# The last stage of a two-layer graph network: the shift moves to GpSimd, the store issues to SyncE

## The diff under test

The shift is made by GpSimd in two instructions, a subtraction from zero once the moments are there and a multiplication once the reciprocal is there. It stands behind the difference of a block and is that of two blocks earlier. VectorE's shift goes away. The stores are issued by SyncE: behind the loads of block b stands the store of block b-7 (the first seven loads have none, and the last seven stores follow at the end). ScalarE issues none.

```diff
@@ -17,6 +17,7 @@
 NT = NPAD + EB
 LT = L + P
 RING = 4
+STORED = 7
 AHEAD = 3
 FILL = 8
 EARLY = NB // RING * RING - RING
@@ -248,8 +249,8 @@
         n_mm, n_sq, n_hd = (sem(n) for n in ("n_mm", "n_sq", "n_hd"))
         n_xin, n_hout = sem_ring("n_xin"), sem_ring("n_hout")
         f_in, f_out = sem_ring("f_in"), sem_ring("f_out")
-        f_diff, f_sum, f_stats, f_var, f_sd, f_recip, f_scale, f_done, f_clip, f_first = (
-            sem(n) for n in ("f_diff", "f_sum", "f_stats", "f_var", "f_sd", "f_recip", "f_scale", "f_done", "f_clip", "f_first"))
+        f_diff, f_sum, f_stats, f_var, f_sd, f_recip, f_minus, f_scale, f_done, f_clip, f_first = (
+            sem(n) for n in ("f_diff", "f_sum", "f_stats", "f_var", "f_sd", "f_recip", "f_minus", "f_scale", "f_done", "f_clip", "f_first"))
         block = ctx.enter_context(nc.Block())
 
         @block.sync
@@ -400,7 +401,17 @@
                     sp.wait_ge(f_first, done(b - RING))
                     load_h(b, r)
                 sp.dma_start(fa[:, r, :].rearrange("p (c d) -> p c d", c=CH), ax2_rows[:, ds(b * CH, CH), :]).then_inc(f_in[r], 16)
-            over(sp, NB, load)
+                if not (isinstance(b, int) and b < STORED):
+                    store_out(*last_of(b, r, k, STORED)[0:2])
+
+            def store_out(b, r):
+                hold(f_done, done(b))
+                sp.dma_start(out_rows[:, ds(b * CH, CH), :], fo[:, r, :].rearrange("p (c d) -> p c d", c=CH)).then_inc(f_out[r], 16)
+            over(sp, NB, load, peel=2)
+            for b in range(NB - STORED, NB):
+                store_out(b, b % RING)
+            for r in range(RING):
+                sp.wait_ge(f_out[r], 16 * turns(r))
 
         @block.gpsimd
         def _(pool):
@@ -475,7 +486,18 @@
                 pool.wait_ge(f_in[r], 32 * (k + 1))
                 after(pool, f_clip, done(b - 2))
                 nc.gpsimd.tensor_tensor(fv[:, r % 2, :], fa[:, r, :], fh[:, r, :], ALU.subtract).then_inc(f_diff, 1)
+                if not (isinstance(b, int) and b < 2):
+                    shift(b - 2, (r - 2) % RING)
+
+            def shift(b, r):
+                pool.wait_ge(f_var, done(b))
+                nc.gpsimd.tensor_tensor(fscale[:, r, 2, :], zero[:, 0:CH], fmv[:, r, :, 0], ALU.subtract).then_inc(f_minus, 1)
+                pool.wait_ge(f_recip, done(b))
+                pool.wait_ge(f_minus, done(b))
+                nc.gpsimd.tensor_tensor(fscale[:, r, 2, :], fscale[:, r, 2, :], fscale[:, r, 1, :], ALU.mult).then_inc(f_scale, 1)
             over(pool, NB, difference)
+            for b in (NB - 2, NB - 1):
+                shift(b, b % RING)
 
         @block.scalar
         def _(act):
@@ -597,24 +619,14 @@
                                                scale=fscale[:, r, 1, c:c + 1], bias=fscale[:, r, 2, c:c + 1])
                 ins.then_inc(f_done, 1)
 
-            def store_out(b, r):
-                act.wait_ge(f_done, done(b))
-                act.dma_start(out_rows[:, ds(b * CH, CH), :], fo[:, r, :].rearrange("p (c d) -> p c d", c=CH)).then_inc(f_out[r], 16)
-
             def last(b, r, k):
                 peeled = b if isinstance(b, int) else NB
                 act.wait_ge(f_var, done(b))
                 nc.scalar.activation(fscale[:, r, 0, :], fmv[:, r, :, 1], ACT.Sqrt, bias=eps[:, 0:1]).then_inc(f_sd, 1)
                 if peeled >= 1:
                     result(b - 1, (r - 1) % RING, k if r else k - 1)
-                if peeled >= 2:
-                    store_out(b - 2, (r - 2) % RING)
-            over(act, NB, last, peel=2)
+            over(act, NB, last)
             result(NB - 1, (NB - 1) % RING, (NB - 1) // RING)
-            for b in (NB - 2, NB - 1):
-                store_out(b, b % RING)
-            for r in range(RING):
-                act.wait_ge(f_out[r], 16 * ((NB - r + RING - 1) // RING))
 
         @block.vector
         def _(dve):
@@ -885,11 +897,6 @@
                 dve.wait_ge(f_sd, done(b))
                 v.reciprocal(fscale[:, r, 1, :], fscale[:, r, 0, :]).then_inc(f_recip, 1)
 
-            def shift(b, r):
-                dve.wait_ge(f_recip, done(b))
-                v.scalar_tensor_tensor(out=fscale[:, r, 2, :], in0=fmv[:, r, :, 0], scalar=-1.0, in1=fscale[:, r, 1, :],
-                                       op0=ALU.mult, op1=ALU.mult).then_inc(f_scale, 1)
-
             def last(b, r, k):
 
                 peeled = b if isinstance(b, int) else NB
@@ -904,15 +911,11 @@
                     inverse(b - 2, (r - 2) % RING)
                 if peeled >= 1:
                     moments(b - 1, (r - 1) % RING)
-                if peeled >= 2:
-                    shift(b - 2, (r - 2) % RING)
             over(dve, NB, last)
             statistics(NB - 1, (NB - 1) % RING)
             inverse(NB - 2, (NB - 2) % RING)
             moments(NB - 1, (NB - 1) % RING)
-            shift(NB - 2, (NB - 2) % RING)
             inverse(NB - 1, (NB - 1) % RING)
-            shift(NB - 1, (NB - 1) % RING)
 
         @block.tensor
         def _(pe):
```

## What the kernel has to compute

```python
edge_index = jnp.stack([src, dst])
x = _layernorm(x + _L0_gnn_ref(x, edge_index, W_edge, b_edge, W_res, b_res), axis=-1)  # edge messages, segment max
# _L1_gnn_ref: ax = spmm(vals, rows, cols, x); ax = alph * spmm(vals, rows, cols, ax)
#              return jnp.clip(nan_to_num(ax - x), -10.0, 10.0)
x = _layernorm(x + _L1_gnn_ref(x, alpha_train, edge_weight, src, dst), axis=-1)

def _layernorm(x, axis=-1, eps=1e-05):
    m = jnp.mean(x, axis=axis, keepdims=True)
    v = jnp.var(x, axis=axis, keepdims=True)
    return (x - m) / jnp.sqrt(v + eps)
```

## The kernel as it stood

| | before |
|---|---|
| median of 3 runs | 3275.46 us (3274.65 to 3284.42) |
| the profiled execution | 3269.11 us, span 3267.4 us |
| busy over the whole span: PE, DVE, ACT, POOL | 71%, 50%, 25%, 76% |
| last stage, from 3040 to 3240 us | 76 blocks (x76 of the shift, L890) |

### Profiler output for the unedited kernel

The page is one execution under the profiler, slowest core; times in us unless marked ns, Lnnn a source line. Parts: engine busy times, 40 slices in busy tenths (PEclk is TensorE's granted clock), DMA queues, the critical chain, the costliest instruction groups (busy, mean ns, idle before and its releaser), DMA issues.

```text
span 3267.4 us, 50001 instructions
## 1 busy us (share of the span) xinstructions
PE 2311.5 (71%) x12152; PEld 1901.6 (58%) x12152; DVE 1648.4 (50%) x6518; ACT 806.6 (25%) x2164; POOL 2498.5 (76%) x2071
## 2 busy tenths in 40 slices
PE   6777777777776565656563877777777776763998
PEld 5656565565654555555553867776767766761333
DVE  6666667666766444444442433233333333322998
ACT  3444444444442000000000000000000000002999
POOL 7777777777777888888888778888888878886443
PEclk8777777777776555555555877777777777776999
DMA  7666666666775555555554545545544544434887
GB/s 208 206 206 205 206 206 208 205 204 205 222 212 167 89 88 88 88 88 87 88 86 83 130 103 108 109 98 109 109 109 98 109 108 109 98 75 107 297 298 255
DMA packets 410867, 479.58 MB, mean 147 GB/s; under 512 B 164690, under 2 KB 253394, under 8 KB 410818
## 3 DMA queue, kind: packets, MB, share of 16 engines
q1 hardware_dynamic: 216946, 311.68, 31.6%
q0 software_dynamic: 150528, 64.35, 18.0%
q10 hardware_dynamic: 43344, 103.04, 8.4%
HBM read 298.33 MB, written 180.49 MB: 147 GB/s over the span
## 4 chain that ended last, share of the span: by engine, by line
POOL 46%; issue 17%; DMA 13%; DVE 11%; PE 9%; ACT 2%; SPq 0%; DVEq 0%; ACTq 0%; POOLq 0%
POOL ax L439 15%; POOL early L432 12%; POOL axe L439 11%; POOL hd L446 8%; DMA ax<-sums,addi_b 8%; DMA axe<-sums,addi_a 4%; PE pQ L952 4%; DVE late L874 3%; PE pD L941 2%; DVE early L734 2%; DVE late L881 2%; PE pD L1029 1%; ACT early L526 1%; DVE late L899 1%; DVE late L843 1%
## 5 line engine op out<-in xcount | busy, mean ns | idle before, releaser
L432 POOL DMA_INDIRECT early<-in_x,gidx x784 | 760.0, 969 | 239.3 <-issue 238.2
L439 POOL DMA_INDIRECT ax<-sums,addi_b x392 | 617.9, 1576 | 132.4 <-issue 116.2
L439 POOL DMA_INDIRECT axe<-sums,addi_a x392 | 612.0, 1561 | 119.6 <-issue 104.7
L1029 PE MATMUL pD<-vals,early 128*128 128x64 f32 x1960 | 337.2, 348 | 300.1 <-ACT sums L583 300.0
L583 ACT ACTIVATE sums<-pD 128x256 f32<-128x256 f32 x196 | 75.1, 383 | 1866.8 <-DMA ax<-sums,addi_b 1115.5
L1029 PEld LDWEIGHTS pD<-vals,early 128*128 128x128 f32 x1960 | 323.3, 260 | 320.0 <-issue 320.0
L1007 PE MATMUL pB<-ident,middle 128*64 128x128 f32 x3136 | 468.8, 322 | 31.4 <-DMA middle<-axe 31.4
L446 POOL DMA_INDIRECT hd<-hsc,sput x392 | 381.8, 974 | 123.5 <-issue 104.3
L1007 PEld LDWEIGHTS pB<-ident,middle 128*64 128x64 f32 x3136 | 445.4, 168 | 40.7 <-issue 31.6
L843 DVE SCALAR_TENSOR_TENSOR early<-srow,scolf,pQ 128x128 f32<-128x128 int32 (+3 forms) x392 | 198.2, 543 | 500.0 <-PE pD L1029 500.0
L952 PE MATMUL pQ<-early 112*128 112x225 f16 x1568 | 279.6, 362 | 212.3 <-DVE tot L756 209.3
(11 more groups left out here) (119 smaller groups left out, 3109.7 us busy)
## 6 DMA issues: line engine op xcount, KB each, us to landing
srow<-in_src_row SPq DMA_DIRECT2D x294, 256.0 KB, 3.9
middle<-axe SPq DMA_DIRECT2D x392, 128.0 KB
axe<-zero ACTq DMA_DIRECT2D x96, 512.0 KB
late<-in_xt SPq DMA_DIRECT2D x98, 256.0 KB, 3.7
hd<-late SPq DMA_DIRECT2D x98, 256.0 KB, 4.5
ax<-zero ACTq DMA_DIRECT2D x98, 256.0 KB
keep<-nf_row SPq DMA_DIRECT2D x196, 128.0 KB, 3.1
late<-hd SPq DMA_DIRECT2D x98, 256.0 KB, 3.0
```

Source lines behind the costliest of these rows:

```text
L432: nc.gpsimd.indirect_dma_start(rows[:, r, g % G, half_row:half_row + D], None, x, at(gidx[:, b * 2 * G + g:b * 2 * G + g + 1])).then_inc(p ...
L439: nc.gpsimd.indirect_dma_start(table_, at(addi[ph][:, col:col + 1]), sums[:, b % 2, g, :], None, compute_op=ALU.add).then_inc(into, 16)
L1029: ins = nc.tensor.matmul(half(pD, q)[:, i * D:(i + 1) * D], lhs, vals[:, q, j * D:(j + 1) * D], start=(j == i), stop=(j == js[-1]))
```

## On the chip

Change in run time: +2.6%.

| | before | after |
|---|---|---|
| median | 3277.31 us (3274.65 to 3284.42, 4 runs) | 3361.68 us (3359.39 to 3361.87, 4 runs) |
| the profiled execution | 3269.11 us, span 3267.4 us | 3361.74 us, span 3360.0 us |

The ratio is 1.026, with a 95% interval from 1.0248 to 1.0273: the kernel became 84 us slower. In the changed kernel the lines of the last stage are L488 (difference), L494 and L497 (the shift's subtraction and multiplication on GpSimd), L906 and L907 (clipping), L1052, L1054 and L1055 (products), L886 (statistics), L898 (reciprocal), L893 (moments), L625 (square root), L618 (results) and L409 (store).

The account below looks back on a forecast made before the run. It took a GpSimd-VectorE loop of about 3.6 us per block to bound the last stage: 98 blocks by (3.6 - 2.63) gives 95 us more, plus a few us for TensorE's clock, predicting 3375 us, range 3345 to 3425.

Parts of the forecast that it names:

- the ring: Last stage: difference, clipping, statistics, reciprocal, GpSimd multiplication, next difference, one turn per block; about 3.6 us against 2.63, 95 us more.
- The full engines before: Last stage: TensorE, ScalarE and VectorE busy 97% and more of 2.63 us per block, so removed work cannot bring much.
- two crossings between engines: Handovers between engines in each block's loop of the last stage, estimated at about 0.1 us each.
- the ceiling on the gain: Last stage, if GpSimd kept ahead: blocks at ScalarE's 2.57 us, 6 us less, 3269 us; chance of faster 0.03.
- The clock: Last stage: TensorE working some 70% of the time gets a granted clock below full; a few us more.
- The stores: Stores on SyncE, last stage: seven blocks behind, issued well before their buffer is written again, so they have slack.

## Review

### Why the prediction was right

The kernel took 3361.68 us where 3277.31 were measured before: a slowdown of 84 us, forecast as a slowdown to 3375 us with a range from 3345 to 3425. The main cause is the place of the shift in GpSimd's order. GpSimd's multiplication for block b-2 stands between its differences of b and b+1 and waits for a reciprocal that VectorE makes only after it has clipped b, and the clipping of b waits for the difference of b. So every block goes once around difference, clipping, statistics, reciprocal, multiplication. Adding nothing but that wait to the kernel before made it take 3349.35 us against 3275.71, 74 of the 84 us; most of the rest is the multiplication's own time in the ring, about 9 us between the two traces. Moving the shift two blocks back with all else as in the change brought it to 3284.49 us.

**The full engines before.** The prediction said that TensorE, ScalarE and VectorE were all near full in the last stage and that the work taken from VectorE and ScalarE could bring no more than about 6 us. The stores moved alone gave 3275.49 against 3275.71 us, a ratio of 1.0002. In the best arrangement tried, with the shift on GpSimd one block later and the difference held behind the clipping, the kernel took 3269.42 against 3276.88 us, 7 us less, at 77 blocks in 200 us. So the ceiling on the gain had the right size, and ScalarE is still busy 19.83 of 20 us there. How it was reached is not confirmed: the prediction thought of blocks at ScalarE's 2.57 us, and that kernel's trace has one block in 2.63 us (255.5 us for 97), where the kernel before has 2.67.

**The ring.** The prediction drew it from the program's order and put a turn at 3.6 us per block, with an estimated 0.4 us in it for the multiplication and two crossings between engines. A plain turn in the trace of the changed kernel is 3.46 us: 1.92 us from clipping to the end of the reciprocal and 1.26 for the difference, both as said, and 0.28 for the rest, since the difference starts 0.16 us behind the start of the multiplication and the crossings are smaller than 0.1 us each. About one turn in four takes 3.80 us, mostly because GpSimd issues its next difference later, and the prediction had no such turns. The mean of 3.55 us is so close to 3.6 partly because the two misses offset each other. Before, a block took 2.67 us over the whole stage and not the 2.63 of a count over 200 us. So the ring cost 86 us and not 95.

**The clock, the term that missed.** The prediction added a few us because TensorE would work some 70% of the time and the profile of before had lower clocks in slices with such a share. TensorE was busy 15.81 of 20 us, 79%, and its granted clock was 1.00 in every window of 20 us from 3020 to 3340 us. The stage starts at a clock of 0.50 in both kernels and reaches 1.00 within about 10 us in both. The term was worth nothing. Forecast were almost 100 us more than before, measured were 84: about 9 us of the difference are the size of the ring and 4 to 5 us this term, and the last 2 us are no more than one kernel's runs differ by.

**The stores.** The prediction gave them slack on SyncE, and with them moved alone the kernel ran at a ratio of 1.0002. The shift moved alone took 3361.23 us, so it carries all of the slowdown.

**What the prediction did not see.** It held that the order of semaphores was the whole coupling between the two engines. For the change itself this was enough, since there the clipping waits for the difference anyway and takes 427 ns. It is not enough for the repair: with the shift one block later the kernel still took 3342.39 us, because the difference then ran beside the first clipping instruction, which took 1190 ns. Making the difference wait for the clipping as well brought it to 3269.42 us.

### What to carry to other kernels

When an instruction is moved into another engine's queue, look at what it waits for and at what stands behind it in that queue: an engine that ran ahead can become tied to the engine that it waits for, and then the period is the whole loop of latencies, here 3.55 us per block in place of 2.67, for an instruction of 0.2 us on an engine less than half busy. Place such work behind the point where its input is ready anyway, and then read the durations of the other engines again, since an engine released at another moment can lie over an instruction that it slows. In these traces the idle time by releaser showed the first kind of coupling; the second showed only as a longer mean duration of an unchanged instruction.

### What the runs showed of the hardware that was not expected

VectorE's clipping instruction (tensor_scalar, 128x512 in float32, from SBUF to SBUF) and GpSimd's subtraction of two tiles of SBUF did not progress together. The clipping took 427 ns in the changed kernel, where it starts after the subtraction, and 1190 ns in the mean (955 to 1443 ns) in the kernel with the shift one block later, where it starts 0.1 to 0.6 us into it and always ends 0.27 to 0.29 us behind it. The profile counts the stall as busy time: VectorE shows only 2.1 us idle before these instructions in 200 us. It also goes the other way: GpSimd's small subtraction of 128x8, which starts there while the clipping still runs, took 385 ns against 204 in the changed kernel. A small instruction with two SBUF inputs suffered too: in the kernel before with one wait added, VectorE's shift of 128x8 had a mean of 903 ns. In the kernel before it had a mean of 159 ns, with a median of 135 and a longest of 483 where it happened to meet a difference. The timeline of the kernel with the wait added (L477 is the difference, L891 the shift):

```profile
3104.03 1.27 POOL L477 TENSOR_TENSOR late<-late 128x512 f32<-128x512 f32 x1 [2.11 <-DVE late L887]
3104.48 0.85 DVE L891 SCALAR_TENSOR_TENSOR late<-late 128x8 f32<-128x8 f32 x1
```

The difference ends at 3105.30 and the shift at 3105.33. The moments (one input), most of which ran beside the same difference, kept their 153 ns. The Trainium skill, "SBUF — State Buffer", section "Who interferes with whom", says that VectorE and GpSimd share a pair of ports as an exclusive lock: a tensor_scalar in a two-port mode, or an instruction with two SBUF inputs beside a GpSimd instruction that reads SBUF, is held up until the GpSimd instruction that started first has ended. The traces agree with that rule: 1190 against 427 ns, 903 against 159, and no change at 153. That the clipping ran in a two-port mode is taken from its hold-up; no trace names the mode.

TensorE's granted clock stayed at 1.00 in the last stage of the changed kernel, once it had risen from the 0.50 with which the stage begins in both kernels (it is at 1.00 about 10 us on), while TensorE was busy 79% of the time, with short pauses in every block (the product behind the clipping waited 41.5 us in 200, the sum of 18.6 and 22.9 us of its two groups). In the profile of the kernel before, the slices of the earlier stages with TensorE busy 7 or 8 tenths of the time show a granted clock of 7 or 8 tenths. Why the two differ is open.
